# Second attention with keys on the partitions: row maxima from a first pass, then transposed scores, exponentials and values held stationary

## What was changed

The second attention gets the keys on the partitions. A group is one pair of heads and half of the queries (512); it has 16 steps of 128 keys. A first pass (`look_scores`) makes the scores with queries on the partitions, from the three-part queries and keys, in 1024-column units, and VectorE keeps their maxima. GpSimd writes the negated maximum times the query's scale, in three bfloat16 parts, into spare columns of the staged queries, which TensorE turns into `q_now`. The second scores have rounded integer keys (`ki_stack`, with three parts of the inverse key scale in spare rows) as the stationary operand and 512 queries moving, so that the exponential gets the key's scale per partition. The rounded weights move against `v_int` (32 columns, padded) as the stationary operand; the row sums are products of the float32 exponentials with a column of ones (`sum_col`). Four products of a kind write four 32-row slices of `out`; they are added and turned by a product with `fold`. The loop is unrolled: 256 steps in place of 8 passes of a 32-step loop. `keys1_block` also makes the integer keys, and `queries1_block` the three-part scaled queries.

```diff
 keys1_block, TensorE and ScalarE, per batch:
-                    for n in range(TB):
-                        pe.wait_ge(stacked, b * TB + n + 1)
+                    pe.wait_ge(ints_staged, b + 1)
+                    for n in range(2 * TB):
+                        pe.wait_ge(stacked, b * 2 * TB + n + 1)
...
-                    for n in range(TB):
-                        act.wait_ge(turned, b * TB + n + 2)
-                        act.activation(sh.k_stack[:, 2 * n:2 * n + 2, bass.ds(b * KEYS, KEYS)],
+                    act.activation(stage_int[:, :, 0:3, :], scaled[:, :, :].unsqueeze(2).to_broadcast([P, KH, 3, HD]),
+                                   ACT.Copy).then_inc(ints_staged, 1)
+                    for n in range(2 * TB):
+                        act.wait_ge(turned, b * 2 * TB + n + 2)
+                        pair = 2 * (n % TB)
+                        act.activation((sh.k_stack, sh.ki_stack)[n // TB][:, pair:pair + 2, bass.ds(b * KEYS, KEYS)],
...
 keys1_block, VectorE, per batch:
+                    dve.tensor_copy(sh.k_scale[:, bass.ds(b * KT, KT), :], scale[:, :].rearrange("p (k h) -> p k h", k=KT))
...
+                    step(dve.tensor_copy(stage_int[:, :, 3, 0:3], thrice(inverse)))
+                    step(dve.tensor_tensor(rest[:, :], inverse[:, :], stage_int[:, :, 3, 0], ALU.subtract))
+                    step(dve.tensor_copy(stage_int[:, :, 3, 3:6], thrice(rest)))
+                    step(dve.tensor_tensor(stage_int[:, :, 3, 6:9], thrice(rest), stage_int[:, :, 3, 3:6], ALU.subtract))
...
 queries1_block, VectorE, for each half of the queries:
+                    now, parts = queries[:, own, :], sh.q_stage[:, own, :, :]
+                    step(dve.tensor_scalar(now, now, MAGIC, -MAGIC, ALU.add, ALU.add))
+                    step(dve.tensor_tensor(now, now, scale.unsqueeze(2).to_broadcast([P, TH // 2, HD]), ALU.mult))
+                    step(dve.tensor_copy(parts[:, :, 0, :], now))
+                    step(dve.tensor_tensor(now, now, parts[:, :, 0, :], ALU.subtract))
+                    step(dve.tensor_copy(parts[:, :, 1, :], now))
+                    step(dve.tensor_tensor(parts[:, :, 2, :], now, parts[:, :, 1, :], ALU.subtract))
...
 attention1_block:
+    PAIRS, HALF = H // 2, NT // 2
+    GROUPS = 2 * PAIRS
+    CHUNKS = NK
+    UNITS = HALF * NK * P // 512
+    STEPS = GROUPS * CHUNKS
+    AHEAD = CHUNKS + 5
+    QW = HALF * P
+    EXPS, ROUNDED = 4, 4
+    TURN_AT, OUT_AT, TAKE_AT = 14, 6, 3
...
+        look = [ctx.enter_context(nc.psum_tensor(f"look{i}", [P, 2, 512], F32)) for i in range(2)]
+        score = [ctx.enter_context(nc.psum_tensor(f"score1_{i}", [P, 512], F32)) for i in range(2)]
+        out = [ctx.enter_context(nc.psum_tensor(f"out1_{i}", [P, 512], F32)) for i in range(2)]
...
+                def look_scores(n):
...
+                    if at >= 2:
+                        pe.wait_ge(look_read, at - 1)
+                    for h in range(2):
+                        rows = slice(64 * h, 64 * h + 64)
+                        last = pe.matmul(look[at % 2][:, h, :], sh.q_stack[rows, t * PAIRS + p, :],
+                                         sh.k_stack[rows, p, kc * 512:(kc + 1) * 512], start=True, stop=True)
+                    last.then_inc(look_done, 1)
...
+                def scores(step, h):
+                    group, c = step // CHUNKS, step % CHUNKS
+                    if step:
+                        pe.wait_ge(exp_done, 2 * step - 1 + h)
...
+                    rows = slice(64 * h, 64 * h + 64)
+                    pe.matmul(score[h][:, :], sh.ki_stack[rows, group % PAIRS, c * P:(c + 1) * P],
+                              q_now[group % 2][rows, :], start=True, stop=True).then_inc(score_done, 1)
+
+                def sums(first, part):
+
+                    group = first // CHUNKS
+                    pe.wait_ge(exp_done, 2 * first + 4)
...
+                    for i in range(2):
+                        for h in range(2):
+                            rows = slice((2 * i + h) * ROW, (2 * i + h + 1) * ROW)
+                            last = pe.matmul(out[group % 2][rows, part * 256:(part + 1) * 256], sum_col[:, :],
+                                             exps[(first + i) % EXPS][:, h, part * 256:(part + 1) * 256],
...
+                def weigh(first):
...
+                    pe.wait_ge(round_done, first + 2)
+                    for i in range(2):
+                        for h in range(2):
+                            rows = slice((2 * i + h) * ROW, (2 * i + h + 1) * ROW)
+                            last = pe.matmul(out[group % 2][rows, :], sh.v_int[:, c + i, 2 * (group % PAIRS) + h, :],
+                                             rounded[(first + i) % ROUNDED][:, h, :],
...
+                for step in range(STEPS + 3):
+                    if step < STEPS:
+                        scores(step, 0)
+                    if step >= 3:
+                        sums((step - 3) // 2 * 2, (step - 3) % 2)
+                    if step < STEPS:
+                        scores(step, 1)
+                        if step + AHEAD < GROUPS * UNITS:
+                            look_scores(step + AHEAD)
+                    if step >= 4 and step % 2 == 0:
+                        weigh(step - 4)
+                    if step % CHUNKS == TURN_AT and step // CHUNKS + 1 < GROUPS:
+                        turn_queries(step // CHUNKS + 1)
+                    if step % CHUNKS == OUT_AT and step > CHUNKS:
+                        fold_out(step // CHUNKS - 1)
+                fold_out(GROUPS - 1)
...
 GpSimd, per step:
+                    pool.tensor_scalar(rounded[step % ROUNDED][:, :, :], exps[step % EXPS][:, :, :], MAGIC, -MAGIC,
+                                       ALU.add, ALU.add).then_inc(round_done, 1)
...
 ScalarE, per step:
+                        if step >= EXPS:
+                            act.wait_ge(sums_done, 2 * ((step - EXPS) // 2) + 2)
+                            act.wait_ge(round_done, step - EXPS + 1)
+                        for h in range(2):
+                            act.wait_ge(score_done, 2 * step + h + 1)
+                            act.activation(exps[step % EXPS][:, h, :], score[h][:, :], ACT.Exp, bias=ln255[:, :],
+                                           scale=sh.k_scale[:, c, 2 * (group % PAIRS) + h:2 * (group % PAIRS) + h + 1]
+                                           ).then_inc(exp_done, 1)
...
 VectorE, per step:
+                    dve.wait_ge(look_done, at + 1)
+                    dve.tensor_reduce(most[n // UNITS % 2][:, n % UNITS // KT, :, n % KT], look[at % 2][:, :, :], AX.X,
+                                      ALU.max).then_inc(look_read, 1)
```

More of the change, by code:

```diff
@@ L1347, in _, with thrice @@
                     step(dve.tensor_scalar(scaled[:, :, :], scaled[:, :, :], MAGIC, -MAGIC, ALU.add, ALU.add))
[L1348 to L1351, removed]
+                    dve.sem_inc(ints_ready, 1)
+                    dve.tensor_copy(sh.k_scale[:, bass.ds(b * KT, KT), :], scale[:, :].rearrange("p (k h) -> p k h", k=KT))
+                    step(dve.tensor_tensor(keys[:, :, :], scaled[:, :, :], over(scale), ALU.mult))
+                    dve.wait_ge(turned, b * 2 * TB + 1)
+                    def thrice(tile):
+                        return tile[:, :].unsqueeze(2).to_broadcast([P, KH, 3])
+                    step(dve.tensor_copy(stage_int[:, :, 3, 0:3], thrice(inverse)))
+                    step(dve.tensor_tensor(rest[:, :], inverse[:, :], stage_int[:, :, 3, 0], ALU.subtract))
+                    step(dve.tensor_copy(stage_int[:, :, 3, 3:6], thrice(rest)))
+                    step(dve.tensor_tensor(stage_int[:, :, 3, 6:9], thrice(rest), stage_int[:, :, 3, 3:6], ALU.subtract))
+                    step(dve.tensor_copy(stage[:, :, 0, :], keys[:, :, :]))
+                    step(dve.tensor_tensor(parts[:, :, :], keys[:, :, :], stage[:, :, 0, :], ALU.subtract))
                     step(dve.tensor_copy(stage[:, :, 1, :], parts[:, :, :]))
@@ L1417, in take @@
                         in1=sh.bq1_scaled[:, :], op0=ALU.mult, op1=ALU.add)
-                step(dve.memset(stage[:, :, 3, :], 0.0))
+                step.each((dve.memset(stage[:, :, 3, :], 0.0), dve.memset(sh.q_stage[:, :, 3, :], 0.0)))
                 for half in range(2):
@@ L1476, in attention1_block @@
[L1476 to L1488, removed]
+        exps = [sb(f"exps{i}", [P, 2, QW]) for i in range(EXPS)]
@@ new lines, in attention1_block @@
+        rounded = [sb(f"rounded{i}", [P, 2, QW], BF16) for i in range(ROUNDED)]
+        q_now = [sb(f"q_now{i}", [P, QW], BF16) for i in range(2)]
+        most = [sb(f"most{i}", [P, HALF, 2, UNITS // HALF]) for i in range(2)]
+        top, shift, rest = (sb(n, [P, HALF, 2]) for n in ("top", "shift", "rest"))
+        taken, recip, ln255 = sb("taken", [P, QW]), sb("recip", [P, HALF, 2]), sb("ln255", [P, 1])
+        sum_col, fold = sb("sum_col", [P, ROW]), sb("fold", [P, 2 * ROW])
```

(175 more changed lines are left out.)

144 lines of the change are left out of this document (37 added, 107 removed).

## The computation

```python
q = (x @ Wq + bq).reshape(1, B * N, H, hd)
kv = (cond @ Wkv + bkv).reshape(1, -1, 2, H, hd)
k, v = (kv[:, :, 0], kv[:, :, 1])
...
q = _fq_sym(q, axis=-1)      # round(q / s) * s, s = max|q| / 127 along the channels
k = _fq_sym(k, axis=-1)
v = _fq_sym(v, axis=2)       # s along the keys
attn = jnp.einsum('bhqd,bhkd->bhqk', q, k)
attn = jax.nn.softmax(attn.astype(jnp.float32), axis=-1)
attn = _fq_unsigned(attn, axis=-1)   # round(attn / s) * s, s = max(attn) / 255 of a row
out = jnp.einsum('bhqk,bhkd->bhqd', attn, v)
...
return out @ Wp + bp
```

## The kernel as it stood

| what | value |
|---|---|
| median of 3 executions | 1367.86 us (1364.8 to 1370.44) |
| profiled execution: own time / span | 1368.29 us / 1366.5 us |
| mean granted clock of TensorE, share of full speed | 0.911 |
| keys and queries stage | ends at about 645 us |
| second attention | from about 645 us; its last exponentials begin soon after 1142 us |
| busy over the span: PE, DVE, ACT, POOL | 1074.7, 962.2, 779.9, 509.0 us |
| busy from 800 to 900 us: PE, DVE, ACT, POOL | 87.64, 89.07, 91.09, 60.55 us |

### Its profile

The page is one execution under the profiler, slowest core; times in us unless marked ns, Lnnn a source line. Parts: engine busy times, 40 slices in busy tenths (PEclk is TensorE's granted clock), DMA queues, the critical chain, the costliest instruction groups (busy, mean ns, idle before and its releaser), DMA issues. The chain is left out here.

```text
span 1366.5 us, 29790 instructions
## 1 busy us (share of the span) xinstructions
PE 1074.7 (79%) x9581; PEld 816.0 (60%) x9686; DVE 962.2 (70%) x1933; ACT 779.9 (57%) x1234; POOL 509.0 (37%) x533
## 2 busy tenths in 40 slices
PE   2799944699999984654788888888888888459993
PEld 1555533589999973543455555555555556448993
DVE  6222256368888747996698989898998997636874
ACT  1466621127777511122598989889898986113770
POOL 5366523400000031311365656566565653340004
PEclk9999975799999997885899999999999999579997
DMA  3766561417777510100000000000000000142983
GB/s 139 196 174 176 160 202 58 135 43 227 223 219 227 172 55 31 47 0 1 1 2 0 0 0 0 0 0 0 0 0 0 0 0 0 47 137 59 270 262 95
DMA packets 81978, 114.75 MB, mean 84 GB/s; under 512 B 9488, under 2 KB 52112, under 8 KB 81552
## 3 DMA queue, kind: packets, MB, share of 16 engines
q1 hardware_dynamic: 78144, 104.78, 25.9%
q0 software_dynamic: 3072, 8.39, 1.9%
q10 hardware_dynamic: 720, 1.06, 0.2%
HBM read 87.98 MB, written 26.21 MB: 84 GB/s over the span
## 5 line engine op out<-in xcount | busy, mean ns | idle before, releaser
L1586 POOL TENSOR_SCALAR rounded_a<-exps_a 128x1024 f16<-128x1024 f32 x256 | 270.3, 1056 | 188.8 <-ACT exps_a L1606 171.3
L1628 DVE TENSOR_REDUCE most_a<-look 128x1 f32<-128x512 f32 x522 | 334.2, 680 | 8.3 <-PE look L1496 5.1
L1606 ACT ACTIVATE exps_a<-score,offset_a,q_scale 128x1024 f32<-128x1024 f32 x258 | 307.9, 1202 | 2.9 <-PE score L1496 2.8
L1496 PE MATMUL look<-k_stack,queue_a 128*128 128x512 bf16 x473 | 168.9, 394 | 53.9 <-DVE most_a L1628 47.8
L1526 PEld LDWEIGHTS turn_a<-ident_half,rounded_a 128*128 128x128 f16 x2056 | 133.1, 99 | 87.3 <-issue 38.1
L1526 PE MATMUL turn_a<-ident_half,rounded_a 128*128 128x128 f16 x2056 | 159.1, 221 | 16.9 <-DVE turned_a L1675 12.1
L1617 ACT ACTIVATE turned_a<-turn_a 128x1024 bf16<-128x1024 f16 x128 | 131.1, 1024 | 55.1 <-PE turn_a L1526 55.1
L1496 PE MATMUL score<-k_stack,queue_a 128*128 128x512 bf16 x460 | 144.2, 386 | 4.0
L978 POOL DMA_INDIRECT xn_f<-expert_rows_out,place_f x16 | 15.8, 990 | 319.5 <-DMA expert_rows_out<-rows_out_f 315.3
L1675 DVE TENSOR_SCALAR turned_a<-turn_a 128x1024 bf16<-128x1024 f16 x128 | 88.4, 691 | 50.8 <-PE turn_a L1526 50.8
L1518 PEld LDWEIGHTS out_a<-v_int,turned_a 128*128 128x128 bf16 x2064 | 88.2, 97 | 48.1 <-DVE raw_a L1648 2.6
(11 more groups left out here) (297 smaller groups left out, 2588.4 us busy)
## 6 DMA issues: line engine op xcount, KB each, us to landing
weights_raw_f<-in_gu_f SPq DMA_DIRECT2D x125, 256.0 KB
weights_raw_f<-in_d_f SPq DMA_DIRECT2D x125, 128.0 KB
keys<-flat_k_halves SPq DMA_DIRECT2D x40, 256.0 KB, 4.6
rows_in_f<-expert_rows_in SPq DMA_DIRECT2D x34, 256.0 KB, 3.3
expert_rows_out<-rows_out_f SPq DMA_DIRECT2D x32, 256.0 KB, 3.2
flat_k_halves<-flat_k SPq DMA_DIRECT2D x20, 256.0 KB, 2.5
queries<-flat_q_halves SPq DMA_DIRECT2D x80, 64.0 KB, 2.5
expert_rows_in<-blank_o SPq DMA_DIRECT2D x1, 4608.0 KB, 13.8
```

Of the source, the lines that this page charges most:

```text
L1496: return pe.matmul(bank[:, j * 512:(j + 1) * 512], queue[:, h, :], sh.k_stack[:, h // 2, c * HK + j * 512:c * HK + (j + 1) * 512], start=T ...
L1586: pool.tensor_scalar(rounded[n % 4][:, :], exps[n % 4][:, :], 1.0, SHIFT, ALU.mult, ALU.add).then_inc(round_done, 1)
L1606: act.activation(exps[n % 4][:, :], score[c][:, :], ACT.Exp, bias=offset[:, h % SLOTS, :], scale=sh.q_scale[:, tile_of(t, n) * H + h, :], ...
L1628: dve.tensor_reduce(most[:, n // 2 % 2, at:at + 1], look[:, j * 512:(j + 1) * 512], AX.X, ALU.max).then_inc(most_done, 1)
```

## On the chip

Slower: a run takes 36.1% more time than it did.

| what | before | after |
|---|---|---|
| median of the executions | 1369.87 us (10) | 1863.51 us (9; 1859.27 to 1871.12) |
| ratio to before | | 1.3609, 95% interval 1.3586 to 1.3632 |
| span of the profiled execution | 1366.5 us | 1864.1 us |
| keys and queries end, second attention begins | 645 us | 665 us |
| second attention, begin to end | 645 to 1152 us: 507 us | 665 to 1648 us: 983 us |

The kernel became 494 us slower. The spans differ by 497.6 us: the second attention takes 476 us more, the stages ahead of it 20 us, and what lies behind it takes about the same time as before (216 against 214 us).

The account below looks back on a forecast made before the run. Four engines near 1.3 us in one ordered loop were taken as 1.45 us a step: 371 us, plus 26 and 6, about 403. Saving 92 less 25 given back is net 67 less: 1300 us, 1260 to 1350 in 8 of 10.

Parts of the forecast that it names:

- GpSimd still rounds 1056 ns: Second attention, each step: GpSimd's rounding keeps its old 1056 ns, with some 0.2 us of shift arithmetic.
- four engines near 1.3 us a step: Second attention loop: ScalarE, VectorE, GpSimd and TensorE each near 1.3 us, so 1.45 us a step with little slack.
- a gain of 92 us: Second attention: the stage falls from about 495 to about 403 us, saving about 92 us.
- A second term: Row sums of a step, priced from the first attention's four 32-column float32 products: 26.8/84 = 0.32 us together.
- An exponential of 512 columns: ScalarE in the second attention: about 0.65 us each, two per step, so 1.3 us.
- The old stage: Old second attention: a pair of steps every 3.63 us, 256 steps 465 us, about 495 us with start and end.
- The reduction of 1024 columns of scores: VectorE in the second attention: one 1024-column reduction per step in place of two of 512, 1220 ns.
- The additions ahead of the stage: Keys and queries: about 7.6 us per query half, perhaps 2.5 us per key batch; together about 25 us given back.
- The mechanism of the gain: Second attention: removing the turning transposes and both their evictions takes ScalarE's weight copies away; stage saves about 92 us.
- The rival named in the prediction: Second attention: single score bank per head makes exponentials and products alternate, 1.8 us a step, 1390 us; slower given 0.09.

## Afterwards

### Why the prediction was wrong

**The cause of the result.** GpSimd's rounding takes 3627 ns an operation in the changed kernel, against 1056 ns before, because it was written as two additions, + MAGIC and - MAGIC, in place of a multiplication by 1.0 and an addition. 256 of them, at one every 3.60 us with some shift arithmetic between them, fill 949 us (694.6 to 1643.5), where the whole stage had taken 507. TensorE waits for the rounded weights, and ScalarE and VectorE wait for TensorE. With only that pair changed to a multiplication by 1.0 and an addition of 0.0 (the weights then not rounded to integers) the operation took 1044 ns and the kernel 1350.1 us in place of 1863.5; this pair is called the fast pair below. With only that pair put into the old kernel the operation took 3637 ns and the kernel 1858 us in place of 1370.

**The step that failed: "GpSimd still rounds 1056 ns".** The prediction was 1300 us, from 1260 to 1350. It put four engines near 1.3 us a step, GpSimd among them, took 1.45 us for a step of the loop, 403 us for the stage, and a gain of 92 us. GpSimd's duration was taken from a row of the same shape on the same engine, but of another pair of operations: the old line multiplied by 1.0 and added 1024, the new one adds MAGIC and -MAGIC. A row prices an operation only with its arithmetic. GpSimd needed 3.71 us a step in place of 1.3 (949 us over 256 steps), and with it the stage took 983 us in place of 403, and the gain of 92 us became a loss of 476.

The Trainium skill, on the page GPSIMD Engine Reference, section 4.1, calls elementwise work of GpSimd with one input "roughly line-rate" beside VectorE. The fast pair is near that, 1044 ns for 1024 columns, against 1226 for VectorE's reduction and 690 for VectorE's own pair of additions on as many; GpSimd's pair of additions is not, 3627 ns, and the measurement decides.

**A second term was mis-sized, and is covered by the first.** The prediction took 0.32 us for the row sums of a step, four 32-column float32 products, by counting their records four to a group. One float32 product leaves two records: the changed kernel issues 256 times 4 = 1024 sum products and its page counts 2048; with bfloat16 sums it counts 1024. So eight records make a group, the 26.8 us over 336 records of the first attention are 0.64 us a group, and with the fast pair on GpSimd the timeline shows 0.64 us for eight. With the fast pair a step took 1.68 us in place of the 1.45 predicted, TensorE busy for 98.8 of 100 us and ScalarE for 88.5; 0.23 us times 256 is the 59 us by which this stage (462 us, from 667.6 to 1129.6) was longer than the predicted 403. Whether the sums alone account for the 0.23 us was not shown: with the fast pair and bfloat16 sums TensorE stayed at 1.2 GHz and the step took 2.13 us.

An exponential of 512 columns took 775 ns alone and 0.72 us back to back, not 0.65; behind GpSimd that was hidden. The old stage was priced a little short, at 495 us where it lasted 507: most pairs of steps begin 3.63 us apart, as the prediction has it, but from the first exponential to the last (655.7 to 1147.1 us, 258 of them) the mean is 3.82 us.

**What was right.** The reduction of 1024 columns of scores takes 1225 ns (1220 forecast). The additions ahead of the stage cost 20 us (25 forecast), though not as they were split: the integer values are written 12 us later, at 631.3 in place of 619.2 us, so the keys add 12 us (10 forecast; with the fast pair 15 were measured), and the queries add 8 more (15 forecast). The mechanism of the gain was there, if smaller than forecast: without the turning transposes and their evictions, and with the fast pair, the stage took 462 us in place of 507, and the kernel 1.5% less than before, even with the additions ahead of it. With the rounding kept, in two fast operations of 1047 ns each, the kernel took 1551 us: the two together still set the pace. So no run kept the rounding and beat the old kernel.

**The rival named in the prediction**, exponentials and products alternating on one score bank at 1.8 us a step, does not explain the result: with GpSimd's pair alone changed back, the step fell from 3.71 to 1.68 us on the same single banks. It may still have a part in that 1.68, which is nearer to its 1.8 than to the predicted 1.45: the loads of keys for the scores waited for exponentials for 119 of 300 us there. No run parts it from the sums. The range missed because all ways considered, up to the rival's 1390 us, kept GpSimd's price.

### What to carry to other kernels

Where a change touches an operation's arithmetic, price it from a row with the same pair of operations on the same engine, not from one of the same shape; on GpSimd, between a multiplication with an addition and two additions, the price differed by a factor of 3.5. An engine that was busy for 60 of 100 us becomes the one that sets the pace with such a factor, so recheck all four engines, not only those whose work the diff moves. And before records are divided into groups, count how many records one instruction leaves.

### What the runs showed of the hardware

GpSimd's time for 128x1024 elements depends on the operations. In this case: multiplication and addition of constants 1044 to 1056 ns in the loops of the second attention, with output in float16, bfloat16 or float32 (1047), and 1292 ns in the mean of five where the keys' context is split; a minimum and a maximum with scalars from a tile 1233; one addition 2769; two additions 3627 to 3637, with scalars from a tile 3777. VectorE rounds 128x1024 queries with the same two additions of MAGIC in 0.69 us, so the price belongs to GpSimd. Why an addition in first place is slow there, no run tells.

TensorE can stay at the lower clock level through a whole loop in which the profile shows it busy. With the fast pair on GpSimd and the exponentials and row sums in bfloat16, the granted clock was 0.50 from 680 to 1200 us and the kernel took 1450.8 us; with the fast pair and float32 sums, in the same loop on another chip, it was 0.50 from 680 to 700 us, 0.88 in the next 10 us and 0.99 to 1.00 in each 100 us from 700 to 1100, and the kernel took 1350.1 us. Before the loop both were the same: 0.61 from 665 to 680 us, while TensorE made look products with pauses of 0.5 us between them. The kernel with shorter sums for TensorE was thus 100 us slower. The Trainium skill, on the page TensorE: Matmul & The Clock Gate, Part 1, says that the throttled state is the default and that activity releases it. The run with float32 sums agrees, from 0.50 to 1.00 as the loop begins; the run with bfloat16 sums, which stayed at 0.50 in a loop where the profile shows TensorE busy, does not, and the measurement stands. What kept the clock down there was not tried, and that the chip has a part in it is not excluded.
